# Spreading the adjacency blocks evenly among the aggregation matmuls, and splitting the last output tile 384/128 instead of 256/256

## The edit

Two things are changed. On TensorE, in the aggregation of tile `c`, the five blocks stood as two, two and one between stretches of aggregation; now each of the five stands alone between two stretches. The last tile of the second FFN product is cut at column 384 instead of 256; the matmuls, VectorE's additions, statistics and last row operations, and the output's two stores all take their columns from `HALVES`. VectorE's own order of work is not changed.

```diff
-        HALVES = [(0, D // 2), (D // 2, D)]
+        HALVES = [(0, 3 * D // 4), (3 * D // 4, D)]
...
                 for c in range(NT):
                     n = c + 1
-                    aggregate_hi(c, range(0, 12))
+                    aggregate_hi(c, range(0, 10))
                     if n < NT:
                         block(HB * n + 3)
-                        block(HB * n + 4)
+                    aggregate_hi(c, range(10, 14))
                     if c == 2:
                         turn_x1(0)
                     if c == 4:
                         turn_x1(2)
-                    aggregate_hi(c, range(12, TR))
+                    if n < NT:
+                        block(HB * n + 4)
+                    aggregate_hi(c, range(14, TR))
                     biases(c)
-                    aggregate_lo(c, range(0, 6))
                     if n + 1 < NT:
                         block(HB * (n + 1))
+                    aggregate_lo(c, range(0, 7))
+                    if n + 1 < NT:
                         block(HB * (n + 1) + 1)
-                    aggregate_lo(c, range(6, 17))
+                    aggregate_lo(c, range(7, 14))
                     if n + 1 < NT:
                         block(HB * (n + 1) + 2)
-                    aggregate_lo(c, range(17, TR)).then_inc(agg_ps, 1)
+                    aggregate_lo(c, range(14, TR)).then_inc(agg_ps, 1)
```

## The computation

```python
h = jnp.maximum(_layernorm(x, axis=-1), 0.0)
xs = h[src]
for r in range(4):
    w_r = jnp.where(edge_type == r, edge_weight, 0.0)
    total_msg += (xs @ W_rel[r] + b_rel[r]) * w_r[:, None]
agg = segment_sum(total_msg, dst, n) / jnp.maximum(segment_sum(edge_weight, dst, n), 1.0)[:, None]
x1 = _layer_norm(h + h @ W_self + b_self + agg, ln1_g, ln1_b)
ffn = jax.nn.gelu(x1 @ W_ffn1 + b_ffn1, approximate=False) @ W_ffn2 + b_ffn2
out = x + _layer_norm(x1 + ffn, ln2_g, ln2_b)
```

## Where the time went without the edit

| | |
|---|---|
| Median of 3 runs | 241.08 us (240.98 to 241.27) |
| Profiled execution, its own time | 240.98 us |
| Its span in the profile | 239.2 us |
| Mean granted TensorE clock | 0.998 of full speed |
| TensorE matmul (PE) busy | 231.3 us, 97% |
| VectorE (DVE) busy | 181.1 us, 76% |
| ScalarE (ACT) busy | 65.5 us, 27% |
| Share of the chain that ended last | PE 91%, DMA 3%, issue 2%, DVE 1% |

### Its profile

How to read it: one execution, slowest core, us unless ns; L and a number is a source line. 1 busy time by engine, 2 the same in 40 slices (tenths; PEclk the granted TensorE clock), 3 DMA queues, 4 the chain that set the end, 5 groups by cost and what they waited for, 6 DMA issues and landing times.

```text
span 239.2 us, 4100 instructions
## 1 busy us (share of the span) xinstructions
PE 231.3 (97%) x1691; PEld 192.2 (80%) x1691; DVE 181.1 (76%) x339; ACT 65.5 (27%) x87; POOL 16.6 (7%) x36
## 2 busy tenths in 40 slices
PE   8899999999999999999999999999999999999990
PEld 8588787777777778888888888878889999887790
DVE  3869769799987877778889798929528789755564
ACT  3752424255062043102102202403315543100000
POOL 8020000000000000000010020002000000011111
PEclk9999999999999999999999999999999999999999
DMA  6867610314005200000000000004600670001211
GB/s 196 220 206 116 265 69 0 96 30 151 0 3 181 88 0 3 0 7 1 3 5 3 0 8 0 3 5 134 217 3 0 215 223 1 0 3 52 61 58 43
DMA packets 10392, 15.95 MB, mean 67 GB/s; under 512 B 2946, under 2 KB 3696, under 8 KB 10370
## 3 DMA queue, kind: packets, MB, share of 16 engines
q1 hardware_dynamic: 10188, 15.49, 21.9%
q10 hardware_dynamic: 182, 0.16, 0.3%
HBM read 14.22 MB, written 1.28 MB: 65 GB/s over the span
## 4 chain that ended last, share of the span: by engine, by line
PE 91%; DMA 3%; issue 2%; DVE 1%; SPq 1%; POOL 0%; ACT 0%; POOLq 0%; DVEq 0%
PE ps L1026 90%; DMA stage<-in_L_gnn_W_self 3%; PE ps L1129 1%; PE ps L1033 1%; SPq L357 1%; POOL small L475 0%; DVE small L1010 0%; DVE t2buf L1009 0%; ACT wring L501 0%; POOLq L177 0%; DVE ybuf L1002 0%; SPq L376 0%; DVEq L177 0%; DVE small L991 0%; DVE small L993 0%
## 5 line engine op out<-in xcount | busy, mean ns | idle before, releaser
L1026 PE MATMUL ps<-wring,hT 128*125 128x512 f32 x300 | 73.2, 399 | 0.8 <-ACT wring L501 0.4
L1026 PEld LDWEIGHTS ps<-wring,hT 128*125 128x125 f32 x300 | 54.5, 185 | 14.3 <-ACT wring L501 0.7
L1026 PE MATMUL ps<-T_hi,AT_hi 125*125 125x512 f32 x100 | 40.0, 400 | 0.0
L1026 PE MATMUL ps<-T_lo,AT_hi 125*125 125x512 f32 x100 | 39.5, 395 | 0.0
L725 DVE TENSOR_TENSOR eqp<-iota_p,pairs 128x1638 f16<-128x1638 f16 x25 | 25.1, 1006 | 7.4 <-PE ps L1026 6.1
L1026 PE MATMUL ps<-T_hi,AT_lo 125*125 125x512 f32 x100 | 26.0, 404 | 0.0
L529 ACT CAST AT_hi<-ps 128x1500 fp32r<-128x1500 f32 (+1 forms) x10 | 12.4, 1236 | 47.2 <-PE ps L1026 47.2
L1026 PEld LDWEIGHTS ps<-kw,eqp 128*128 128x128 f16 x650 | 18.9, 97 | 4.9 <-issue 4.9
L1026 PEld LDWEIGHTS ps<-T_lo,AT_hi 125*125 125x125 f32 x100 | 18.5, 185 | 4.4
L1026 PEld LDWEIGHTS ps<-T_hi,AT_hi 125*125 125x125 f32 x100 | 18.5, 185 | 4.3
L1026 PEld LDWEIGHTS ps<-T_hi,AT_lo 125*125 125x125 f32 x100 | 17.7, 185 | 3.9
(11 more groups left out here) (129 smaller groups left out, 278.7 us busy)
## 6 DMA issues: line engine op xcount, KB each, us to landing
stage<-in_L_gnn_W_rel SPq DMA_DIRECT2D x8, 512.0 KB, 3.7
stage<-in_L_gnn_W_ffn SPq DMA_DIRECT2D x8, 512.0 KB, 3.9
x<-in_x SPq DMA_DIRECT2D x5, 224.0 KB
x_again<-in_x SPq DMA_DIRECT2D x5, 224.0 KB
out<-ybuf SPq DMA_DIRECT2D x4, 224.0 KB
stage<-in_L_gnn_W_self SPq DMA_DIRECT2D x2, 256.0 KB, 5.8
stage<-in_L_gnn_W_self SPq DMA_DIRECT2D x1, 512.0 KB, 7.7
g_bc<-in_L_gnn_ln_g SPq DMA_DIRECT2D x2, 256.0 KB, 5.9
```

The costliest lines, as they stand in the source:

```text
L1026: return nc.tensor.matmul(o, l, r, start=start, stop=stop, skip_group_check=True)
```

## Measured

New time over old: 1.0063, so slower.

| | before | after |
|---|---|---|
| Median | 241.10 us (240.97 to 241.30, 6 runs) | 242.57 us (242.18 to 242.71, 6 runs) |
| Profiled execution | 240.98 us | 242.38 us |
| Its span | 239.2 us | 240.6 us |
| Mean granted clock | 0.998 | 0.993 |

The changed kernel is slower: the ratio is 1.0063, with a 95% interval of 1.0049 to 1.0079.

The account below looks back on a forecast made before the run. TensorE was taken to bound both places. From 241.1 us, the order added 0.8 (switches 0.6, waits 0.2) and the tail 0.8, giving 242.7 us, range 241.7 to 243.5.

Parts of the forecast that it names:

- TensorE bounds, and moving blocks fills nothing: Both changed places: TensorE is busy 97% of the span, without waits for VectorE in the aggregation, so no gaps to fill.
- the prediction's strongest way to a kernel that is not slower: Loads hide under 128 columns, 0.3 us comes back, even spacing pays for its switches: 240.8 us; chance within 0.2%: 0.07.
- The cost of switches, 7 x 0.08 = 0.6 us: Aggregation: 7 more returns from f16 to fp32r work, each exposing a weight load of about 0.08 us.
- Waits for late blocks in the third tile, 0.2 us: Third aggregation tile: VectorE's low half and blocks come later, so TensorE waits an estimated 0.2 us.
- The wide first part, +1.3 us: Last output tile: 24 matmuls of 384 columns take about 0.17 us each, adding 1.3 us over 256 columns.
- The narrow second part, set by the load, 2.6 us: Last output tile: 128-column matmuls step by 0.11 us, the fp32r load's pace; 2.6 us, only 0.2 less than before.
- What comes back behind TensorE, 0.3 us: Behind the last matmul: addition and statistics over 128 columns instead of 256 give back 0.3 us.
- the last row operations keep their length in sum: End of the kernel: the last row operations and the store take as long in sum as before.
- the tail: Last output tile and what follows: TensorE ends 1.1 us later, 0.3 comes back, +0.8 us.

## Looking back

### Why the prediction was right, and which terms were mis-sized

The kernel went from 241.10 to 242.57 us, and 242.7 was predicted. The main cause is TensorE: it had no gaps to fill, and the change gave it more exposed fp32r weight loads, waits for late blocks, and a narrow last part that pays for its loads rather than its columns. Spreading the blocks alone took the kernel from 241.07 to 241.79 us, the narrow cut alone to 241.82; the two add up to the whole loss of 1.47 us.

**TensorE bounds, and moving blocks fills nothing: right.** It is busy 97% of the span before and after, and from the first aggregation matmul to the first of the FFN it took 86.64 us instead of 85.93. Even spacing did not pay for its own switches, as the prediction's strongest way to a kernel that is not slower would have it: the order alone cost 0.72 us.

**The cost of switches, 7 x 0.08 = 0.6 us: the mechanism right, the count wrong.** Where fp32r work begins behind an f16 block, the first matmul takes 0.31 us instead of 0.23. The prediction counted seven more such places. But before the change the low part began right behind the bias matmuls, the last of which has only two columns, too few to hide a load, so that place paid as well; the changed order puts a block there, and one place serves for two. The first three tiles go from four exposed loads to five and the fourth from two to three: four more, 0.33 us. In a variant of the changed kernel whose VectorE order leaves almost no waits, putting one aggregation pair back behind the bias made three more and lengthened the first three tiles by 0.25 us, 0.08 each. Without these waits the new order's first four tiles are 18.33, 18.28, 18.67 and 15.93 us, 0.42 over before. By difference some 0.1 us are left for the more frequent starts of f16 work and small rests; that part was not isolated.

**Waits for late blocks in the third tile, 0.2 us: right in kind, too small.** TensorE waited 0.09 and 0.22 us in the third tile, and also 0.08 in the second, where none was foreseen. Building VectorE's blocks ahead of its statistics took 0.30 us out of these two stages. That variant's whole time did not fall (242.72 us), and in its trace the stretch ahead of the aggregation was 0.66 us longer; two traces of one and the same kernel differ by 0.34 us there, and the rest stays open. So the waits are shown in the stages, not in the whole time.

**The wide first part, +1.3 us: right.** 24 matmuls of 384 columns took 4.22 us, 0.176 each; at 0.117 the 256-column ones take 2.8, so +1.4.

**The narrow second part, set by the load, 2.6 us: right.** The 128-column matmuls step by 0.11 us, at the pace of their weight loads. With f16 weights of the same shape the step fell to 0.058 us and the part became 1.17 us shorter, and the first fp32r matmul of the part, whose own load was hidden behind 384 columns, let the next start after 0.06 us: it is the load that costs, and not the fp32r columns. The Trainium skill, "TensorE: Matmul & The Clock Gate", section "LDWEIGHTS (loading the stationary operand)", prices a load at its columns over 1.2, an estimated 104 ns for 125 columns; the fp32r steps of 0.11 us agree. For f16 weights of 125 columns the measurement decides otherwise: 0.058 us with the matmul.

**What comes back behind TensorE, 0.3 us: half of it came.** The last addition and statistics fell from 0.42 and 0.43 us to 0.29 each. But the two parts' stores are issued one behind the other (0.79 us for both on the sync engine's queue), and the first waits for the row operation of the first, now wider part: 0.48 us before, 0.62 after. The issues begin 0.52 us behind the start of the row operations before (236.33 - 235.81) and 0.65 after (237.74 - 237.09), and the span ends 2.87 and 2.86 us behind them. That the last row operations keep their length in sum was true (0.88 us for both), but by this reading of the trace the first alone counts; no run tested it. Left are 0.15 us, and the trace says +1.0 for the tail instead of +0.8; the cut alone measured +0.75, with an interval of +0.5 to +1.1.

That the sum held so closely is in part luck, as the errors had opposite signs: switches 0.2 to 0.3 us too high, waits 0.1 to 0.2 and the tail 0.2 too low.

### What to carry to other kernels

Before small work is spread among large matmuls on a TensorE without gaps, count the places where a matmul too short to hide the next fp32r weight load stands in front of one; a two-column bias matmul is such a place as much as an f16 block. A tail of narrow matmuls saves hardly any TensorE time below the width at which the load takes over; here that was reached between 256 columns (0.117 us) and 128 (0.11). And read a small change from stage lengths, which repeat to 0.02 us, rather than from the whole time: the stretch ahead of the aggregation, where the same work is done in all eight traces, took from 89.84 to 90.66 us.

### What the runs showed of the hardware that was not expected

A matmul of 128 columns with f16 weights of 125 columns steps by 0.058 us, so the f16 load hides behind 128 columns or nearly so, while the fp32r load of the same shape needs 0.11. The first fp32r matmul of 128 columns, behind one of 384, still started the next after 0.06 us (231.45, then 231.51, in the kernel with the cut alone), and only the later ones stepped by 0.11: one load ahead is hidden.
